# Masks of the last two attentions computed on VectorE, one addition on GpSimd, and new lane orders, in a four-layer graph network

### What is the reference?

```
layer 0 (stages A and B): attention with 8 heads over (adj > 0) | (adj.T > 0) | eye, output projection,
         x = layernorm(x + attn) * ln1_g + ln1_b; ff = relu(x W1.T + b1) W2.T + b2;
         layer output = layernorm(x + ff) * ln2_g + ln2_b
layer 1 (stage B): mean of the neighbours' messages, plus an update product, relu
layer 2 (stage C): attention with 4 heads, weights by edge type t: (adj == t + 1) * (e_src[t] + e_dst[t]),
         leaky relu, entries with adj == 0 masked; then relu, residual and a layernorm for each head
layer 3 (stage D): attention with 8 heads, entries where adj > 0 does not hold masked; output projection
```

### Which lines change?

The masks of stages C and D become a step `remask`, which VectorE computes; GpSimd does no mask any more. The addition `add0` of stage B, which VectorE did in two instructions of 256 columns with one multiply and add each, is done by GpSimd in two passes over all 512 columns: `z = z * rstd`, then `x = x + z`; the statistics that follow wait for the whole sum and no longer for each half. In stage D the old first step `prepare` is gone; in stage C it stays for ScalarE alone. Semaphore counts follow. The order strings of all five engines are new; of each of two strings the first lines are shown.

```diff
--- before.py
+++ after.py
@@ -72,19 +72,19 @@
           ("ff1", 0), ("ff1", 1), ("ff1", 2), ("ff1", 3), ("ff2", 0, 0), ("ff2", 0, 1), ("ff2", 1, 0), ("ff_add", 0), ("ff2", 1, 1), ("ff_add", 1),
           ("stats", "post2"), ("scale", "post2"), ("add0",), ("stats", "pre"), ("scale", "pre"), ("norm", "pre"), ("relu", "pre"),
           ("msg",), ("upd",), ("mean", 0), ("mean", 1), ("mean_add", 0), ("mean_add", 1)),
-    "C": (("prepare",), ("stats", "pre"), ("scale", "pre"), ("norm", "pre"), ("relu", "pre"), ("h2", 0), ("h2", 1),
+    "C": (("prepare",), ("remask",), ("stats", "pre"), ("scale", "pre"), ("norm", "pre"), ("relu", "pre"), ("h2", 0), ("h2", 1),
           *FOUR, ("types_out",), ("types_add",), ("types_mean",), ("types_gain",), ("types_end",)),
-    "D": (("prepare",), ("stats", "pre"), ("scale", "pre"), ("norm", "pre"), ("relu", "pre"), ("v",), ("q",), ("k",),
+    "D": (("remask",), ("stats", "pre"), ("scale", "pre"), ("norm", "pre"), ("relu", "pre"), ("v",), ("q",), ("k",),
           *eight(), ("attn_out",), ("attn_add",)),
 }
 
 TAKES = {
     "sync": {"attn_add"},
-    "gpsimd": {"prepare", "resid", "stats", "scale", "types_mean"},
+    "gpsimd": {"resid", "add0", "stats", "scale", "types_mean"},
     "scalar": {"prepare", "setup", "more", "relu", "v", "q", "k", "exp", "move", "spread", "carry", "ff1", "msg", "rows", "h2", "slope"},
     "tensor": {"setup", "adj_turn", "norm", "v", "q", "k", "scores", "turn", "weigh", "spread", "attn_out", "ff1", "ff2", "msg", "upd", "mean",
                "h2", "rows", "strips", "types_out"},
-    "vector": {"setup", "more", "add0", "stats", "scale", "relu", "masks", "v", "q", "k", "top", "recip", "normal", "attn_add", "ff1", "ff_add", "upd", "mean_add",
+    "vector": {"remask", "setup", "more", "stats", "scale", "relu", "masks", "v", "q", "k", "top", "recip", "normal", "attn_add", "ff1", "ff_add", "upd", "mean_add",
                "h2", "rows", "sum", "edges", "types_add", "types_mean", "types_gain", "types_end"},
 }
 
@@ -92,25 +92,24 @@
 ORDER = {
-    "sync": ("1210223130231030"),
...
+    "sync": ("3101223012130230"),
...
+    "vector": ("000001121100121001001100113213102231102233332212210213132033021201231121220102121122122022111102312101211111221213312132"
...
@@ -122,7 +121,7 @@
     "A": {"x_loaded": 16, "adj_loaded": 16, "adjf_ready": 1, "adjT_psum": 1, "mask_ready": 1, **LN, "hb_ready": 2, "adj_float": 1, "xplus": 1,
           "q_high": 2, "q_low": 2, "k_high": 2, "k_low": 2, **HEADS_OF_8, "r1_ready": 1},
     "B": {**{n: 3 * k for n, k in LN.items()}, "zT_psum": 2, "hT_ready": 2, "hT_low": 2, "hm_ones": 1,
-          "r1n_ready": 2, "ff1_psum": 4, "ff_act": 6, "ff_dve": 2, "ff2_psum": 2, "r2_ready": 2, "xa_ready": 2,
+          "r1n_ready": 2, "ff1_psum": 4, "ff_act": 6, "ff_dve": 2, "ff2_psum": 2, "r2_ready": 2, "z_scaled": 1, "xa_ready": 1,
           "l1_psum": 2, "hm_ready": 1, "upd_ready": 1, "msg_psum": 2, "deg_step": 6, "msg_ready": 2, "xb_ready": 2},
     "C": {"beyond_col": 1, "beyond_flag": 1, "mask_again": 1, **{n: k for n, k in LN.items() if n != "hT_low"}, "count_psum": 1,
           "l2_psum": 2, "h2_ready": 2, "ends_ready": 2, "lr_psum": 1, "lr_ready": 1,
@@ -135,11 +134,11 @@
 SHARED = {**dict.fromkeys(("adjT_psum", "v_psum", "q_psum", "k_psum", "wo_psum", "ff1_psum", "ff2_psum", "l1_psum", "msg_psum", "count_psum",
                            "l2_psum", "lr_psum", "c2_psum"), "product"),
           **dict.fromkeys(("hT_ready", "q_high", "k_high"), "high_half"), **dict.fromkeys(("hT_low", "q_low", "k_low"), "low_half"),
-          **dict.fromkeys(("r1_ready", "r2_ready", "xa_ready", "xb_ready", "xc_ready", "out_ready"), "x_step"),
+          **dict.fromkeys(("r1_ready", "r2_ready", "xb_ready", "xc_ready", "out_ready"), "x_step"),
           **dict.fromkeys(("c2_ready", "o2_ready", "o2_gain"), "o2_step"),
-          **dict.fromkeys(("hb_ready", "adj_float", "xplus", "hm_ones", "r1n_ready", "mask_again", "x_bias"), "pool_made"),
+          **dict.fromkeys(("hb_ready", "adj_float", "xplus", "hm_ones", "r1n_ready", "z_scaled", "xa_ready", "x_bias"), "pool_made"),
           **dict.fromkeys(("adjf_ready", "ff_act", "hm_ready", "beyond_col", "h2_ready", "lr_ready", "z_slope"), "act_made"),
-          **dict.fromkeys(("mask_ready", "ff_dve", "upd_ready", "ends_ready", "lr_low", "s_sum"), "dve_made"),
+          **dict.fromkeys(("mask_ready", "ff_dve", "mask_again", "upd_ready", "ends_ready", "lr_low", "s_sum"), "dve_made"),
           "hln_step": "ln_step", "hln_rstd": "ln_rstd"}
 TOTAL, BEFORE = {}, {}
 for s in PER_GRAPH:
@@ -348,13 +347,12 @@
                     pool.wait_ge(sem(l, s, "ln_step"), nth(s, "ln_step", at, 5 * n + 5))
                     nc.gpsimd.tensor_tensor(rstd[l][:], var[l][:], power[:, 0:NT], ALU.pow).then_inc(sem(l, s, "ln_rstd"), 1)
 
-                if s in "CD" and what == "prepare":
-
-                    before = "A" if s == "C" else "C"
-                    pool.wait_ge(sem(l, before, "negmax"), nth(before, "negmax", at, PER_GRAPH[before]["negmax"]))
-                    pool.wait_ge(sem(l, "A", "adj_float"), nth("A", "adj_float", at, 1))
-                    nc.gpsimd.tensor_scalar(mask[l][:], adjn[l], 0.0, MASKED, ALU.is_equal if s == "C" else ALU.is_le, ALU.mult)\
-                        .then_inc(sem(l, s, "mask_again"), 1)
+                if what == "add0":
+                    pool.wait_ge(sem(l, "B", "ln_z"), nth("B", "ln_z", at, 4))
+                    pool.wait_ge(sem(l, "B", "ln_rstd"), nth("B", "ln_rstd", at, 2))
+                    nc.gpsimd.tensor_tensor(z[l][:], z[l][:], rstd[l][:, :, None].broadcast_to([P, NT, D]), ALU.mult).then_inc(sem(l, "B", "z_scaled"), 1)
+                    pool.wait_ge(sem(l, "B", "z_scaled"), nth("B", "z_scaled", at, 1))
+                    nc.gpsimd.tensor_tensor(x_s[l][:], x_s[l][:], z[l][:], ALU.add).then_inc(sem(l, "B", "xa_ready"), 1)
                 if what == "resid":
                     if at < LANES:
                         pool.wait_ge(rows_loaded, 16)
@@ -734,7 +732,7 @@
 
             def normalise_from(s, name, l):
                 return {("A", "pre"): ("A", "x_loaded", 16, 0, x_s[l]), ("B", "post1"): ("A", "r1_ready", 1, 0, z[l]),
-                        ("B", "post2"): ("B", "r2_ready", 1, 1, z[l]), ("B", "pre"): ("B", "xa_ready", 1, 1, x_s[l]),
+                        ("B", "post2"): ("B", "r2_ready", 1, 1, z[l]), ("B", "pre"): ("B", "xa_ready", 1, 0, x_s[l]),
                         ("C", "pre"): ("B", "xb_ready", 1, 1, x_s[l]), ("D", "pre"): ("C", "xc_ready", 1, 0, x_s[l])}[s, name]
 
             for s, at, what, arg in in_order("vector"):
@@ -777,13 +775,6 @@
                     for t in range(NT):
                         V.scalar_tensor_tensor(z[l][:, t, :], r2[l][:, t, :], mv[l][:, t, 0:1], row("ln2_g"), ALU.subtract, ALU.mult)\
                             .then_inc(sem(l, "B", "ln_z"), 1)
-                if what == "add0":
-                    dve.wait_ge(sem(l, "B", "ln_rstd"), nth("B", "ln_rstd", at, 2))
-                    dve.wait_ge(sem(l, "A", "xplus"), nth("A", "xplus", at, 1))
-                    for t in range(NT):
-                        dve.wait_ge(sem(l, "B", "ln_z"), nth("B", "ln_z", at, 3 + t))
-                        V.scalar_tensor_tensor(x_s[l][:, t, :], z[l][:, t, :], rstd[l][:, t:t + 1], x_s[l][:, t, :], ALU.mult, ALU.add)\
-                            .then_inc(sem(l, "B", "xa_ready"), 1)
                 if what == "scale" and arg[0] != "post2":
                     n = LN_NO[s, arg[0]]
                     src = normalise_from(s, arg[0], l)[4]
@@ -800,6 +791,12 @@
                         V.tensor_tensor(low, of_psum[:], high, ALU.subtract).then_inc(sem(l, s, "hT_low"), 1)
                     else:
                         V.scalar_tensor_tensor(low, of_psum[:], 0.0, high, ALU.max, ALU.subtract).then_inc(sem(l, s, "hT_low"), 1)
+                if what == "remask":
+                    before = "A" if s == "C" else "C"
+                    dve.wait_ge(sem(l, before, "negmax"), nth(before, "negmax", at, PER_GRAPH[before]["negmax"]))
+                    dve.wait_ge(sem(l, "A", "adj_float"), nth("A", "adj_float", at, 1))
+                    V.tensor_scalar(mask[l][:], adjn[l], 0.0, MASKED, ALU.is_equal if s == "C" else ALU.is_le, ALU.mult)\
+                        .then_inc(sem(l, s, "mask_again"), 1)
                 if what == "masks":
                     dve.wait_ge(sem(l, "A", "adjT_psum"), nth("A", "adjT_psum", at, 1))
                     V.tensor_scalar(mask[l][:], b[0][:], 0.0, MASKED, ALU.is_le, ALU.mult).then_inc(sem(l, "A", "mask_ready"), 1)
```

(17 more changed lines are left out.)

### Where does the old version spend its time?

The page is one execution under the profiler, slowest core; times in us unless marked ns, Lnnn a source line. Parts: engine busy times, 40 slices in busy tenths (PEclk is TensorE's granted clock), DMA queues, the critical chain, the costliest instruction groups (busy, mean ns, idle before and its releaser), DMA issues.

```text
span 542.6 us, 11804 instructions; the slowest of 8 cores (539.7 to 542.6 us)
## 1 busy us (share of the span) xinstructions
PE 503.7 (93%) x4170; PEld 420.0 (77%) x4170; DVE 433.8 (80%) x1635; ACT 366.8 (68%) x1086; POOL 162.0 (30%) x155
## 2 busy tenths in 40 slices
PE   2999999999999999997999999999999998877997
PEld 1889878977888789765888778997698977547765
DVE  5678673779898889897999776898985989898753
ACT  3388985327829726799538976579846248983994
POOL 1710032345163231430537002073431551045000
PEclk9878999999999999999999999999999999998999
DMA  7930000000000010001000010100000000000001
GB/s 219 310 125 2 3 0 2 1 2 2 1 21 2 1 60 1 2 1 40 5 18 1 2 59 9 34 1 1 2 2 0 2 1 1 2 1 2 2 21 58
DMA packets 10657, 13.83 MB, mean 25 GB/s; under 512 B 992, under 2 KB 9312, under 8 KB 10592
## 3 DMA queue, kind: packets, MB, share of 16 engines
q1 hardware_dynamic: 10592, 13.03, 8.0%
HBM read 10.93 MB, written 2.10 MB: 24 GB/s over the span
## 4 chain that ended last, share of the span: by engine, by line
PE 60%; DVE 16%; ACT 15%; issue 3%; POOL 3%; DMA 1%; DVEq 0%; SPq 0%; ACTq 0%; POOLq 0%
PE bank L502 48%; PE bank L601 8%; ACT pr L465 7%; ACT pT L472 4%; DVE pr L831 3%; PE bank L543 2%; DVE st L769 2%; DVE pT L850 1%; POOL rstd L349 1%; DMA pT<-wqkv 1%; PE bank L625 1%; ACT pr L460 1%; DVE z L792 1%; DVE x L785 1%; DVE x L988 1%
## 5 line engine op out<-in xcount | busy, mean ns | idle before, releaser
L465 ACT ACTIVATE pr<-pr,nmax 128x256 f32<-128x256 f32 x320 | 159.6, 509 | 13.5 <-DVE nmax L831 11.5
L349 POOL TENSOR_TENSOR rstd<-var,power 128x2 f32<-128x2 f32 x48 | 35.5, 741 | 256.2 <-DVE var L774 256.0
L831 DVE CUSTOM_DVE_ANT_0 pr<-bank,mask 128x256 f32<-128x256 f32 x256 | 94.1, 420 | 20.0 <-PE bank L502 19.7
L472 ACT ACTIVATE pT<-bank 128x512 f32<-128x512 f32 x160 | 92.4, 598 | 21.8 <-PE bank L601 21.0
L601 PE MATMUL bank<-ident,pr 128*128 128x128 f32 x640 | 93.7, 280 | 8.5 <-ACT pr L465 5.8
L601 PEld LDWEIGHTS bank<-ident,pr 128*128 128x128 f32 x640 | 72.1, 142 | 24.3 <-ACT pr L465 10.7
L502 PE MATMUL bank<-qk 32*128 32x256 f32 x768 | 59.5, 295 | 6.9 <-DVE qk L823 2.2
L465 ACT ACTIVATION_READ_ACCUMULATOR pr<-pr,nmax 128x1 f32 x320 | 64.4, 201 | 0.0
L502 PEld LDWEIGHTS bank<-qk 32*128 32x128 f32 x768 | 48.7, 186 | 18.8 <-issue 3.9
L502 PE MATMUL bank<-w_s,pr 128*128 128x256 f32 x256 | 59.9, 381 | 0.0
L442 ACT ACTIVATE qk<-bank 128x512 fp32r<-128x512 f32 x32 | 19.1, 597 | 52.5 <-PE bank L543 52.4
(11 more groups left out here) (144 smaller groups left out, 1098.5 us busy)
## 6 DMA issues: line engine op xcount, KB each, us to landing
x<-x SPq DMA_DIRECT2D x8, 256.0 KB, 3.3
adji<-adj SPq DMA_DIRECT2D x8, 256.0 KB, 5.6
out<-x SPq DMA_DIRECT2D x8, 256.0 KB, 2.1
pT<-w SPq DMA_DIRECT2D x1, 1024.0 KB, 13.1
w_s<-w SPq DMA_DIRECT2D x1, 1024.0 KB, 11.4
pT<-wqkv SPq DMA_DIRECT2D x1, 768.0 KB, 7.1
rows_s<-rows SPq DMA_DIRECT2D x1, 768.0 KB, 11.2
pr<-wqkv SPq DMA_DIRECT2D x1, 768.0 KB, 11.4
```

What stands on the lines that cost most here:

```text
L349: nc.gpsimd.tensor_tensor(rstd[l][:], var[l][:], power[:, 0:NT], ALU.pow).then_inc(sem(l, s, "ln_rstd"), 1)
L465: nc.scalar.activation(pr[l][:, h % GROUP, t, :], pr[l][:, h % GROUP, t, :], ACT.Exp, scale=-1.0, bias=nmax[l][:, h, t:t + 1], accum_out=r ...
L472: nc.scalar.activation(pT[l][:, h % GROUP], b[h % 2][:], ACT.Copy).then_inc(sem(l, s, "pT_ready"), 1)
L831: V.tensor_tensor_reduce(pr[l][:, h % GROUP, t, :], b[h % 2][:, t, :], mask[l][:, t, :], -QSCALE, HUGE, ALU.add, ALU.min, nmax[l][:, h, t: ...
```

### What were the times without the change?

| | value |
|---|---|
| time, median of 3 runs | 544.57 us (543.96 to 546.7) |
| the profiled execution's own time | 544.4 us |
| its span, slowest core (all 8: 539.7 to 542.6) | 542.6 us |
| TensorE matmul, busy | 503.7 us (93%) |
| VectorE, busy | 433.8 us (80%) |
| ScalarE, busy | 366.8 us (68%) |
| GpSimd, busy | 162.0 us (30%) |
| chain that ended last | PE 60%, DVE 16%, ACT 15%, issue 3%, POOL 3% |

### What was expected?

The prediction took TensorE to bound the kernel nearly everywhere, VectorE only from 470 to 500 us. It summed 544.6 + 1.4 (masks) - 1 (power step) - 2 (lane orders) = 543.0 us, range 537.0 to 549.5 us.

### Faster or slower?

Slower: a run takes 0.68% more time than it did.

The changed kernel takes 548.7 us (median of 15 runs, 547.1 to 585.6) against 544.6 us in the same session; the ratio is 1.0068, with a 95% interval of 1.0043 to 1.0094. It is 0.7% slower. Some executions of any of these kernels, like the one of 585.6 us here, run with the cores of one die at a lower granted clock (0.88 to 0.92 there); they stand in the medians and ranges of this document but in none of its ratios.

The account below looks back on a forecast made before the run.

Parts of the forecast that it names:

- Neither ... the longer addition ... should reach the end.: Lane chains: TensorE chooses among four lanes, so an addition of 2.6 instead of 0.96 us, eight times, costs nothing.
- So the two moves cancel, and the new lane orders decide.: At the end: 1.4 us lost by masks against 1 us gained on GpSimd, so the orders decide.
- The 2 us credited to the new orders from the late stretches: Late stretches: new lane orders take about 2 us from TensorE's 39 idle us; the first 30 us stay.
- The masks: VectorE, 470 to 500 us: the last two masks fall where VectorE is the limit, costing 1.4 us at most.
- The power step: GpSimd: masks no longer hold up this short step; VectorE waited 7.7 us for it, gain below 1 us.
- The strongest way to the other side: Last 70 us: new order pairs lanes worse, VectorE already full, TensorE idles 4 us more: 548.5 us; no chance stated.

### Why was the prediction wrong?

The prediction gave 543.0 us; the kernel took 548.7 us, inside the range given (537.0 to 549.5) but on the other side of the time before.

**The main cause.** The change makes a step longer in each lane's chain, and it brings new lane orders that take up most of that length but pair the lanes worse than the old ones did. The addition that went to GpSimd stands in each lane's chain between two layernorms. On VectorE it took two instructions of 0.48 us; on GpSimd it takes 1.04 and 1.28 us and two hand-overs. With the lane orders of before, both moves together took 565.6 us, 3.6% more. With only the masks moved it was 548.1 us, and with both moves but the two GpSimd passes cut to one column of each half, 548.0 us. So the length of those passes is worth 17.5 us under the old orders. It reaches the end in two ways, of about the same size (means of eight cores): TensorE idles 48.2 us instead of 39.2, and it is busy 511.9 us instead of 503.4 at a mean granted clock of 0.972 instead of 0.985.

The new lane orders hide nearly all of it (4.7 us of VectorE's waits are left) and bring 565.6 down to 548.7 us. What they lose shows where that length is gone: with the addition back on VectorE they took 553.0 us, with the masks back on GpSimd as well 552.3 us, and with the addition cut short they are still 0.42% above the time before (0.07 to 0.76%). What is left in the changed kernel is 0.7%, by the medians mostly the new orders: TensorE idles 12.2 instead of 9.2 us between 60 and 430 us (mean of eight cores), and as much, 12.1 us, with the addition cut short. On the slowest core the clock takes the place of idle time, as said below.

**"Neither ... the longer addition ... should reach the end."** This is the first step that failed. It was argued that TensorE, 93% busy with four lanes, can choose other work while one lane is late. It has no choice: the order strings fix which lane's step comes next, and TensorE waits at that place whether or not another lane is ready (how often one was ready was not looked at). The longer step was given a duration, 2.6 instead of 0.96 us in each of eight chains, which is 13 us in all and near to what was measured (2.44 us from the start of the first pass to the start of the statistics), and then put at nothing; under the old orders its length cost 17.5 us. When the statistics were placed three steps later in VectorE's order, VectorE's wait for the addition fell from 16.0 to 0.8 us and TensorE's wait ahead of the transposes of the scaled rows rose from 12.0 to 20.9 us, at 565.0 us: the lateness only changes the engine that shows it.

**"So the two moves cancel, and the new lane orders decide."** The moves do not cancel: they cost 3.6% under the old orders, and under the new ones they gain (552.3 us with the new orders alone, 548.7 us with the moves as well). The 2 us credited to the new orders from the late stretches are the second step that failed. After 430 us TensorE idles 16.2 us (mean of eight cores) against 16.6 before, a gain of 0.4, while between 60 and 430 us it idles 11.8 to 12.4 us on the eight cores against 8.8 to 9.6. Taken alone the new orders cost 1.3%. That they decide was right, but they do so by making good most of what the longer addition costs, not by a gain over the kernel before.

**The masks.** The mask on VectorE was put at 0.69 us at most, by the one that reads PSUM, and 4 us net. It takes 0.42 us, and the load of VectorE is unchanged (434.6 against 433.8 us). The masks alone cost 0.36% under the old orders (0.12 to 0.61%), about 2 us, so the 1.4 us charged for them was the right size. It was charged to the wrong place: with the masks moved alone TensorE's idle time between 470 and 500 us did not grow (7.2 against 7.4 us), that between 60 and 430 us did (10.1 against 9.2). Under the new orders their place makes no difference that the runs can see.

**The power step.** The masks leaving GpSimd were to free the short power step behind them, for 1 us. VectorE's waits for that step fell from 7.7 to 5.2 us, and a gain "below 1 us at the end" cannot be told apart from nothing in these runs; in the sum it was taken at its upper edge.

**The strongest way to the other side** was that the new order pairs the lanes worse in the last 70 us, with 4 us more idle there and 548.5 us. The time is the measured one, but by luck. The lanes do pair worse, and TensorE idles 3 us more, but in the middle of the kernel; after 430 us it idles no more than before. The rest is the clock. The slowest core of the changed kernel had it at 0.83 from 20 to 60 us and at 0.93 after 430 us, another core of the same run at 0.96 and 0.99; they are 4.4 us apart at the first addition and 8.4 us at the end. Against the slowest core of the kernel before, the slowest core of the changed one has TensorE idle 0.7 us more and busy 4.9 us more. A core of the changed kernel at a mean clock of 0.990 or more takes 541.1 us (540.0 before); at 0.978 or less 547.0 us (546.0 before), and 26 of 112 cores stand there against 7 of 168. The time is that of the slowest of eight, so this dispersion is half of the rise: 1.4 of 2.8 us of span, the mean core's 1.4 us being the other half.

**What stays open.** Which pairs of lanes the new orders set badly was not found: the 3 us more of idle in the middle are spread over many waits, of which none is longer than 1.1 us on the core looked at. Nor was it shown why more cores of the changed kernel end with a low mean clock, or why the longer passes under the old orders bring the clock down from 0.985 to 0.972: the new orders with the addition back on VectorE idle TensorE 44.8 us, 6 us more than before, at a mean clock of 0.986, so idle time alone does not do it. Whether a better set of strings for the new division exists is open too; the orders that were tried beside the two given ones were made by moving steps within them, not by a new search.

### What carries over to other kernels?

Where each engine goes through its work in a fixed order, an engine at 93% is no proof that others' delays are hidden: lengthening a step in each of eight chains by 15 us in all cost 17.5 us here, about half as idle time of the busiest engine and half as a lower granted clock. Price such a step at the place where the busiest engine next meets that lane. Judge a division of work and its order together, since of the two orders here each was the better one for its own division only; but try the move under the old order too, for it shows the bill (here 3.6%) that the new order has to pay back. On eight cores, compare the spread of the cores and not only the slowest one, and split a core's span into busy and idle time of the busiest engine: here the slowest core was slower by busy time, at a lower clock, with hardly more idle time.

### What did the runs show of the hardware?

Some instructions of VectorE that read two tensors from SBUF were held up by tensor_tensor instructions of GpSimd. (Those shown are not the moved addition but the gain and bias of another layernorm, which both kernels have on GpSimd; what changed is what they meet.) In the changed kernel the step that takes a row's smallest value (two SBUF inputs, 256 columns) ran 0.41 to 1.51 us; before, none of its 64 took over 0.43 us. VectorE and GpSimd of core 2 at the longest one:

```profile
399.38 0.76 DVE L893 CUSTOM_DVE_ANT_0 pr<-pT,pr 128x256 f32<-128x256 f32 x1
400.07 0.08 DVE L893 DVE_READ_ACCUMULATOR2_ANT nmax<- 128x1 f32 x1
400.07 1.51 DVE L893 CUSTOM_DVE_ANT_0 pr<-pT,pr 128x256 f32<-128x256 f32 x1
...
398.56 1.30 POOL L376 TENSOR_TENSOR z<-z,rows_s 128x512 f32<-128x512 f32 x1
399.94 1.36 POOL L380 TENSOR_TENSOR z<-z,rows_s 128x512 f32<-128x512 f32 x1
```

The VectorE instruction starts 0.13 us into one on GpSimd and lasts 1.1 us longer than it does alone, until just after GpSimd's end at 401.30 us. The Trainium skill, "SBUF — State Buffer", section "SBUF: two separate sides", says that the two engines share a port pair which the first comer holds for its whole instruction, and that an instruction with two SBUF inputs needs it; the trace agrees. In sum it was no loss here: this step grew by 3.9 us, and two other steps, slowed in the kernel before, fell by 2.8 us (0.88 to 0.69 us and 0.85 to 0.69 us, eight of each, on core 2).

TensorE's clock fell on some cores and not on others at the same point of the same program. Core 5 of the changed kernel, then core 6, in stretches of 5 us:

```profile
455.00:460.00 5.00, 3.99 (x29) 3.14 (x26) 4.90 (x24) 5.00 (x16) 0.00 (x0) 1.00 0.00 0
460.00:465.00 5.00, 3.22 (x34) 2.22 (x32) 4.76 (x21) 4.86 (x17) 0.71 (x1) 1.00 0.02 7
465.00:470.00 5.00, 4.68 (x14) 3.38 (x15) 2.93 (x13) 4.09 (x13) 1.27 (x1) 0.56 0.00 0
...
455.00:460.00 5.00, 3.35 (x35) 2.35 (x33) 4.76 (x20) 4.86 (x17) 0.71 (x1) 1.00 0.02 7
460.00:465.00 5.00, 4.33 (x29) 3.09 (x29) 3.26 (x14) 4.42 (x15) 1.27 (x1) 1.00 0.00 0
```

Core 5 was busy 3.99 and then 3.22 of 5 us and was granted 0.56 of full speed in the next stretch, most of it at the lower level of 1.2 GHz; its matmuls there fell to 14. Core 6 comes to the same work some 5 us earlier, idles nearly as much (busy 3.35 of 5 us), and keeps 2.4 GHz.
